# One round's code on TensorE, three places for S and T, and final factors in the reading of a graph-attention block's sums

### What is the reference?

```python
Wh = (h @ W).reshape(n, H, D)                    # H * D = 512
e = leaky_relu(s1[:, None, :] + s2[None, :, :], 0.2)
att = softmax(where(adj[:, :, None] > 0, e, -big), axis=1)
out = einsum('ijh,jhd->ihd', att, Wh)
x = layernorm(x + act(out))                      # act: none, elu, elu
```

### What does the change do?

TensorE's loop goes over all four rounds with one copy of the round; the wait for the last values stands at the head of each round, with a count that steps once a head. S and T have three places each, used in turn. At a block's end VectorE first takes the denominators out of PSUM, times the row factors (4 small operations: product, sum, reciprocal, final factors), then reads the two sums with the final factors, without the denominator's column, and adds them; the separate normalisation is gone. Outside `attend`, the constants of the self loops are made where they are used, in space that is free there (left out here).

```diff
--- before.py
+++ after.py
@@ -673,7 +673,10 @@
     U = 8
     PAIRS = U // 2
     ROUNDS = NC // U
-    HALF = U // 2
+    RING = 3
+
+    USES = [len(range(b, U, RING)) for b in range(RING)]
+    LAST = (U - 1) % RING
     ctx = ExitStack()
     with ctx:
         def sb(name, shape, dt):
@@ -689,27 +692,28 @@
         f1b = [sb(f"f1b{b}", [P, 1, IB], F32) for b in range(2)]
         y = [sb(f"y{k}", [P, IB], I16) for k in range(PAIRS)]
         w = [sb(f"w{b}", [P, IB], I16) for b in range(2)]
-        S = [sb(f"S{b}", [P, IB], BF16) for b in range(2)]
-        T = [sb(f"T{b}", [P, IB], BF16) for b in range(2)]
-        part = sb("part", [P, 2, NB, CPB, D1], F32)
-        res = part[:, 1, :, :, :].rearrange("p n q d -> p (n q d)")[:, 0:CB * D]
+        S = [sb(f"S{b}", [P, IB], BF16) for b in range(RING)]
+        T = [sb(f"T{b}", [P, IB], BF16) for b in range(RING)]
+        part = sb("part", [P, 2, NB, CPB, D], F32)
+        den = sb("den", [P, NB, CPB, 2], F32)
+        scale = sb("scale", [P, NB, CPB, 2], F32)
         rden = sb("rden", [P, NB, CPB], F32)
         acc = ctx.enter_context(nc.psum_tensor(f"acc_{number}", [P, NB, 512], F32))
         mask32 = mask[:, :, :].bitcast(I32)
         sign_byte = [t[:, :].bitcast(I8).rearrange("p (i k) -> p k i", k=2) for t in y]
         low_byte = [t[:, :].bitcast(I8).rearrange("p (i k) -> p k i", k=2)[:, 1, :] for t in w]
+        sums_of = acc[:, :, 0:CPB * 2 * D1].rearrange("p n (q k d) -> p n q k d", q=CPB, k=2)
 
         v_loaded, v_last_loaded = sem("val_loaded"), sem("val_last_loaded")
         f1_loaded = [sem(f"f1_loaded{b}") for b in range(2)]
         y_ready = [sem(f"y_ready{k}") for k in range(PAIRS)]
         z_ready = [sem(f"z_ready{k}") for k in range(PAIRS)]
         w_ready = [sem(f"w_ready{k}") for k in range(PAIRS)]
-        s_ready = [sem(f"s_ready{b}") for b in range(2)]
-        t_ready = [sem(f"t_ready{b}") for b in range(2)]
-        s_used = [sem(f"s_used{b}") for b in range(2)]
-        t_used = [sem(f"t_used{b}") for b in range(2)]
-        act_t_done = sem("act_t_done")
-        acc_read, sum_ready, rden_ready = sem("acc_read"), sem("sum_ready"), sem("rden_ready")
+        s_ready = [sem(f"s_ready{b}") for b in range(RING)]
+        t_ready = [sem(f"t_ready{b}") for b in range(RING)]
+        s_used = [sem(f"s_used{b}") for b in range(RING)]
+        t_used = [sem(f"t_used{b}") for b in range(RING)]
+        acc_read, den_step = sem("acc_read"), sem("den_step")
         res_ready, res_stored = sem("res_ready"), sem("res_stored")
         start_at_one(nc, sems)
         block = ctx.enter_context(nc.Block())
@@ -728,13 +732,12 @@
                     .then_inc(v_last_loaded if q == ROUNDS - 1 else v_loaded, 16)
 
             def next_values(h, m, q):
-                for b in range(2):
-                    sp.wait_ge(t_used[b], ONE + HALF * (m * ROUNDS + q + 1))
+                sp.wait_ge(t_used[LAST], ONE + USES[LAST] * (m * ROUNDS + q + 1))
                 v_load(h + 1, q)
 
             def store(h, ib, m):
                 sp.wait_ge(res_ready, ONE + m + 1)
-                sp.dma_start(out_v[ib][:, :, bass.ds(h * D, D)], res.rearrange("p (c d) -> p c d", c=CB)).then_inc(res_stored, 16)
+                sp.dma_start(out_v[ib][:, :, bass.ds(h * D, D)], part[:, 0, :, :, :].rearrange("p n q d -> p (n q) d")).then_inc(res_stored, 16)
 
             def head(h, first, last):
                 for ib in range(NIB):
@@ -782,9 +785,9 @@
             def t_part(m, jq):
                 h, R, u = m // NIB, m * ROUNDS + jq, U - 1
                 act.wait_ge(w_ready[PAIRS - 1], ONE + R + 1)
-                act.wait_ge(t_used[1], ONE + HALF * R + HALF - 1)
-                nc.scalar.activation(T[1][:, :], low_byte[(PAIRS - 1) % 2], ACT.Relu, scale=ndelta[:, U * jq + u, bass.ds(h, 1)])\
-                    .then_inc(t_ready[1], 1)
+                act.wait_ge(t_used[LAST], ONE + USES[LAST] * (R + 1) - 1)
+                nc.scalar.activation(T[LAST][:, :], low_byte[(PAIRS - 1) % 2], ACT.Relu, scale=ndelta[:, U * jq + u, bass.ds(h, 1)])\
+                    .then_inc(t_ready[LAST], 1)
 
             def rounds(m, s, last):
                 for k in range(AHEAD, PAIRS):
@@ -820,8 +823,8 @@
                     .then_inc(z_ready[k], 1)
 
             def matrices(m, jq, u, words):
-                h, R, b = m // NIB, m * ROUNDS + jq, u % 2
-                n = HALF * R + u // 2
+                h, R, b = m // NIB, m * ROUNDS + jq, u % RING
+                n = USES[b] * R + u // RING
                 dve.wait_ge(s_used[b], ONE + n)
                 nc.vector.tensor_scalar(S[b][:, :], words, 256.0, beta[:, U * jq + u, 0, bass.ds(h, 1)],
                                         ALU.is_ge, ALU.mult).then_inc(s_ready[b], 1)
@@ -837,7 +840,7 @@
             def shift(m, jq, k):
                 R = m * ROUNDS + jq
                 if k == 1:
-                    dve.wait_ge(t_ready[1], ONE + HALF * R)
+                    dve.wait_ge(t_ready[LAST], ONE + USES[LAST] * R)
                 nc.vector.tensor_scalar(w[k % 2][:, :].bitcast(I32), y[k][:, :].bitcast(I32), 8, -16711936,
                                         ALU.logical_shift_left, ALU.bitwise_and).then_inc(w_ready[k], 1)
 
@@ -854,32 +857,33 @@
                     masked(*follows, 0)
                 low_part(m, jq, k)
 
+            def by_chunk(t):
+                return t.rearrange("p (n q) k -> p n q k", q=CPB)
+
+            def read_weights(m):
+                h, ib = m // NIB, m % NIB
+                rows = by_chunk(rowf[:, bass.ds(ib * CB, CB), bass.ds(2 * h, 2)])
+                dve.wait_ge(t_used[LAST], ONE + USES[LAST] * ROUNDS * (m + 1))
+                nc.vector.tensor_tensor(den[:, :, :, :], sums_of[:, :, :, :, D], rows, ALU.mult).then_inc(den_step, 1)
+                dve.wait_ge(den_step, ONE + 4 * m + 1)
+                nc.vector.tensor_tensor(rden[:, :, :], den[:, :, :, 0], den[:, :, :, 1], ALU.add).then_inc(den_step, 1)
+                dve.wait_ge(den_step, ONE + 4 * m + 2)
+                nc.vector.reciprocal(rden[:, :, :], rden[:, :, :]).then_inc(den_step, 1)
+                dve.wait_ge(den_step, ONE + 4 * m + 3)
+                nc.vector.tensor_tensor(scale[:, :, :, :], rows, rden[:, :, :].rearrange("p n (q o) -> p n q o", o=1)
+                                        .to_broadcast([P, NB, CPB, 2]), ALU.mult).then_inc(den_step, 1)
+
             def read_sums(m):
-                h, ib = m // NIB, m % NIB
-                for b in range(2):
-                    dve.wait_ge(t_used[b], ONE + HALF * ROUNDS * (m + 1))
                 dve.wait_ge(res_stored, ONE + 16 * m)
+                dve.wait_ge(den_step, ONE + 4 * m + 4)
                 for k in range(2):
-                    nc.vector.tensor_tensor(part[:, k, :, :, :],
-                                            acc[:, :, 0:CPB * 2 * D1].rearrange("p n (q k d) -> p k n q d", q=CPB, k=2)[:, k],
-                                            rowf[:, bass.ds(ib * CB, CB), bass.ds(2 * h + k, 1)]
-                                            .rearrange("p (n q) o -> p n q o", q=CPB)
-                                            .to_broadcast([P, NB, CPB, D1]), ALU.mult).then_inc(acc_read, 1)
+                    nc.vector.tensor_tensor(part[:, k, :, :, :], sums_of[:, :, :, k, 0:D],
+                                            scale[:, :, :, k:k + 1].to_broadcast([P, NB, CPB, D]), ALU.mult).then_inc(acc_read, 1)
 
             def add_parts(m):
                 dve.wait_ge(acc_read, ONE + 2 * m + 2)
                 nc.vector.tensor_tensor(part[:, 0, :, :, :], part[:, 0, :, :, :], part[:, 1, :, :, :], ALU.add)\
-                    .then_inc(sum_ready, 1)
-
-            def invert(m):
-                dve.wait_ge(sum_ready, ONE + m + 1)
-                nc.vector.reciprocal(rden[:, :, :], part[:, 0, :, :, D]).then_inc(rden_ready, 1)
-
-            def normalise(m):
-                dve.wait_ge(rden_ready, ONE + m + 1)
-                nc.vector.tensor_tensor(res.rearrange("p (n q d) -> p n q d", n=NB, q=CPB), part[:, 0, :, :, 0:D],
-                                        rden[:, :, :].rearrange("p n (q o) -> p n q o", o=1)
-                                        .to_broadcast([P, NB, CPB, D]), ALU.mult).then_inc(res_ready, 1)
+                    .then_inc(res_ready, 1)
 
             def rest_of(m, follows):
                 with dve.Fori(1, ROUNDS - 1) as jq:
@@ -896,64 +900,63 @@
                 high_part(m + 1, 0, 0)
                 shift(m + 1, 0, 0)
                 masked(m + 1, 0, 1)
+                read_weights(m)
                 read_sums(m)
                 low_part(m + 1, 0, 0)
                 add_parts(m)
-                high_part(m + 1, 0, 1)
-                invert(m)
-                shift(m + 1, 0, 1)
-                masked(m + 1, 0, 2)
-                normalise(m)
-                low_part(m + 1, 0, 1)
+                pair(m + 1, 0, 1, None)
                 pair(m + 1, 0, 2, None)
```

(38 more changed lines are left out.)

### What did one profiled run look like?

One profiled execution on the slowest core, in us unless ns is written; L12 is line 12 of the kernel. 1 busy time (PEld: TensorE's weight loads), 2 busy tenths in 40 slices (PEclk: granted clock), 3 DMA queues, 4 the chain that ended last, 5 costly groups with the idle time before them and its releaser, 6 DMA issues. The chain is left out here.

```text
span 4773.5 us, 200621 instructions
## 1 busy us (share of the span) xinstructions
PE 3994.1 (84%) x86306; PEld 3577.4 (75%) x86306; DVE 3876.4 (81%) x6033; ACT 3250.8 (68%) x2323; POOL 226.9 (5%) x104
## 2 busy tenths in 40 slices
PE   4497898989898968899999999958699999999580
PEld 4345898889888933889898998924699999999350
DVE  5436998999999977999999999978577777777657
ACT  5435888889898833999898988834455555565321
POOL 0032000000000024000000000014000000000000
PEclk7698999999999989999999999979899999999785
DMA  8732111111111054111111111044201010100525
GB/s 335 267 134 90 43 28 38 33 47 28 34 33 46 6 209 168 51 38 37 47 28 38 38 37 47 6 168 177 76 18 50 16 53 18 53 13 9 194 109 211
DMA packets 260472, 366.71 MB, mean 77 GB/s; under 512 B 79200, under 2 KB 177504, under 8 KB 251904
## 3 DMA queue, kind: packets, MB, share of 16 engines
q1 hardware_dynamic: 255872, 352.42, 21.8%
q10 hardware_dynamic: 4224, 8.39, 0.5%
HBM read 242.35 MB, written 118.42 MB: 76 GB/s over the span
## 5 line engine op out<-in xcount | busy, mean ns | idle before, releaser
L779 ACT ACTIVATE y<-f1b,f 128x2048 int8<-128x2048 f32 (+1 forms) x1536 | 2494.8, 1707 | 155.8 <-DVE w L841 124.4
L927 PE MATMUL acc<-val,S 128*128 (+2 forms) x40960 | 1837.9, 202 | 33.3 <-DVE S L826 14.0
L927 PE MATMUL acc<-val,T 128*128 (+2 forms) x40960 | 1792.8, 201 | 16.4 <-issue 13.7
L927 PEld LDWEIGHTS acc<-val,S 128*128 128x128 bf16 x40960 | 1655.8, 99 | 80.6 <-issue 41.4
L927 PEld LDWEIGHTS acc<-val,T 128*128 128x128 bf16 x40960 | 1630.9, 99 | 19.8 <-issue 18.1
L819 DVE TENSOR_TENSOR y<-y,mask 128x1024 int32<-128x1024 int32 (+1 forms) x768 | 796.6, 1037 | 36.7 <-ACT y L779 36.6
L786 ACT ACTIVATE T<-w,ndelta 128x2048 bf16<-128x2048 int8 (+1 forms) x192 | 328.5, 1711 | 557.6 <-PE acc L927 403.1
L826 DVE TENSOR_SCALAR S<-y,beta 128x2048 bf16<-128x2048 int16 (+1 forms) x768 | 505.5, 658 | 236.9 <-PE acc L927 235.9
L830 DVE TENSOR_SCALAR T<-y,beta 128x2048 bf16<-128x2048 int16 (+1 forms) x768 | 505.5, 658 | 147.0 <-PE acc L927 146.4
L826 DVE TENSOR_SCALAR S<-w,beta 128x2048 bf16<-128x2048 int16 (+1 forms) x768 | 503.3, 655 | 0.2 <-PE acc L927 0.2
L841 DVE TENSOR_SCALAR w<-y 128x1024 int32<-128x1024 int32 (+1 forms) x768 | 454.6, 592 | 0.0
(11 more groups left out here) (144 smaller groups left out, 1793.6 us busy)
## 6 DMA issues: line engine op xcount, KB each, us to landing
adj_raw<-in_adj SPq DMA_DIRECT2D x32, 2048.0 KB, 9.9
values<-vh SPq DMA_DIRECT2D x64, 520.0 KB, 2.7
val<-values SPq DMA_DIRECT2D x64, 520.0 KB, 4.0
f1b<-f_rows SPq DMA_DIRECT2D x32, 1024.0 KB, 6.6
attended<-part SPq DMA_DIRECT2D x48, 512.0 KB, 3.3
values<-vh SPq DMA_DIRECT2D x32, 516.0 KB, 2.7
val<-values SPq DMA_DIRECT2D x16, 1032.0 KB, 5.5
x<-in_x SPq DMA_DIRECT2D x16, 1024.0 KB, 6.1
```

Source lines behind the costliest of these rows:

```text
L779: nc.scalar.activation(sign_byte[k][:, 1 - byte, :], f1b[s][:, 0, :], ACT.Sign, bias=f12[:, U * jq + 2 * k + byte, bass.ds(H + h, 1)]).the ...
L927: last = nc.tensor.matmul(acc[:, c // CPB, at:at + D1], M[u % 2][:, c * P:(c + 1) * P], val[:, U * jq + u, v0:v0 + D1], start=False, stop= ...
```

### What were the times without the change?

| what | value |
|---|---|
| median of 3 runs | 4776.83 us (4770.67 to 4777.61) |
| profiled execution | 4775.73 us, span 4773.5 us |
| TensorE products / weight loads busy | 3994.1 us (84%) / 3577.4 us (75%) |
| VectorE busy | 3876.4 us (81%) |
| ScalarE busy | 3250.8 us (68%) |
| GpSimd busy | 226.9 us (5%) |

### Did it help?

Run time went down by 1.3%.

The changed kernel takes 4712.62 us (median of 4 runs, 4711.14 to 4715.0) against 4777.22 us for the kernel before: 64.6 us less by the medians; the ratio of the runs is 0.9868, 95% interval 0.9851 to 0.9885. 117 us less were forecast, and the time lies 0.6 us above the range.

A forecast was written before the change was run, and what follows sets the result against it. In the eight-head layers TensorE and VectorE were taken to share the limit. 32 blocks gaining 4.4 us (141 us) less 16 four-head blocks paying 1.5 us (24 us) gave net 117 us: 4660 us, range 4615 to 4712.

The forecast's parts named there:

- the price of the second attention layer: Second eight-head layer: expected to gain 4.4 us a block like the first, within 32 x 4.4 = 141 us.
- the jump back over two copies of a long round: TensorE at eight-head block ends: taken as the issue gap's source, 4.4 us a block; with one copy it should go.
- paid in the four-head layer: Four-head layer: nothing to give back; added chain and some slower restart cost 16 x 1.5 = 24 us.
- 4.4 us of gap a block: TensorE's issue gap at eight-head block ends: 56.6 us over 13 block ends; less 1.1 us, TensorE gains 3.3 us.
- VectorE's 4.7 us a block for S: VectorE at eight-head block ends: 60.8 us waiting for S over 13 block ends, which it can gain.
- the four small operations: Block end, ahead of the reading: three or four small operations make TensorE wait about 1.1 us longer per block.
- the normalisation taken off VectorE: After the reading: VectorE is spared the 1.22 us normalisation, so its own work stays about level.
- The third place: Block end: lets VectorE work on while TensorE restarts and hides part of that restart; within the 4.4 us a block.
- The danger named: Block ends: jump keeps the issue gap, all 48 blocks pay 1.1 us, about 4830 us; slower by over 0.2%: 0.07.

### Why was the prediction wrong?

The forecast was 4660 us and faster. The direction was right; the gain was 64.6 us, not 117, and the failing step was the price of the second attention layer: it was given the same gain as the first, 4.4 us in each of its 16 blocks, and gained 1.15.

**Main cause.** The gain comes in the main from TensorE's round standing once in its loop: that edit alone took the kernel from 4777.9 to 4706.8 us (-71.1 us). Three places for S and T, the two matrices that VectorE makes for TensorE, brought another 38.0 us on top (4668.8 us), and the new end of the block, with the denominators taken ahead of the reading of the sums, gave back 43.8 us (4712.6 us). The order matters somewhat: with the second copy put back into the changed kernel, 47.8 us were lost.

**The gap that went.** At the start of a block TensorE clears its sums with eight small products. In the kernel before it stood 2.3 to 6 us at every block's end of the first attention layer, after two of the eight, for nothing that the profile names. The prediction took that for the jump back over two copies of a long round. That holds: with one copy the gap vanished and the instruction queue moved 21 packets where it had moved 345; with two copies put back into the changed kernel the gap and the 345 packets returned, and the time rose to 4760.4 us. In each of the 15 gaps of the kernel before one such packet moved; the eight gaps without other traffic took 2.3 to 2.8 us, the seven in which 0.8 to 0.9 MB of data moved as well 4.5 to 6 us. The Trainium skill's page "Runtime: NRT & Kernel Launch", section "Instruction fetch mechanics", says that TensorE's instruction memory holds 2048 instructions, that it is refilled in blocks of 16 KiB, and that a taken branch whose target is not in the current window of two pages stalls until it is fetched. The trace is in line with the first two: packets of 16.4 KB, an eight-head round of 512 products with a weight load each, so that two copies are more than 2048 instructions and one is not, and loading in every block only with two. It does not bear out the window of two pages: a loop over one round of more than 1,000 instructions was not loaded anew (21 packets in the whole kernel).

**The step that failed.** The prediction took a gap and VectorE's wait for S, both from a stretch that lies wholly in the first attention layer, and multiplied a gain of 4.4 us by the 32 blocks of two layers. The first layer gained 4.42 us a block (78.10 to 73.68). The second, the same code on the same shapes, gained 1.15 us (74.57 to 73.42), because it had no such gap to lose: its code was loaded about as often (140 packets from 1940 to 3000 us, 139 from 500 to 1500 us in the first), but TensorE's issue gaps there came to 11.3 us from 1940 to 2960 us, 0.8 us a block. Nor did VectorE have 4.4 us to give there: it was busy for 993.6 of those 1020 us, which leaves 1.9 us a block, against 5.7 us in the first layer. That error is worth 16 x (4.4 - 1.15) = 52 us, about the whole of the missing gain (117 - 64.6 = 52.4 us); two smaller misses nearly cancel, 5 us less paid in the four-head layer than forecast and 6 us that the blocks would give and the time does not show. In these kernels the length of the loop decided whether code is loaded; whether the loading is seen depended on where the code lay. The kernel before with 16 small products put once ahead of the first loop, both copies kept, took 4721.9 us: the first layer's block fell to 73.9 us with 331 packets still loaded, and the gaps inside the second layer's blocks grew. Why one place hides the loading and another does not stays open. The block ends of the second layer in the profile of the kernel before, where all eight clearing products run together, already spoke against the forecast.

**The size of the gap.** The prediction got 4.4 us of gap a block by dividing 56.6 us by 13 block ends. That was a misreading: the 56.6 us are 15 waits, and two of them (4.18 and 4.63 us, ahead of the first clearing product) are waits for the reading of the sums that the profile puts under "issue". The gaps alone are 47.8 us, or 3.7 a block. VectorE's 4.7 us a block for S were in the main the same gap seen from the other side: with one copy alone they fell from 60.8 to 6.6 us in 1000 us. That the first layer still gained 4.42 us, near the 4.4 forecast, is partly luck: one copy brought 4.19 us (the wait for the reading went from 3.8 to 3.1 us as well), the third place 1.36, and the new end took 1.13.

**The new end.** The prediction put the four small operations at 1.1 us more waiting for TensorE and took that off the gain. The size was about right: 0.99 us in the second layer (4.11 against 3.12 us), 0.81 us in the four-head layer (3.74 against 2.93 us). The four-head layer paid 1.17 us a block where 1.5 were forecast. That the normalisation taken off VectorE would leave its work about level was right as well, but what little it spared was not won in the eight-head blocks: with the old end and everything else changed VectorE was busy 996.4 of 1000 us and waited 2.7 us for S; with the new end TensorE restarts 1 us later in each block, and VectorE waits 18.6 us in 14 blocks (1.3 us each) for S. So all three layers lost about 1 us a block to the new end: 15 x (1.13 + 0.96 + 1.02) = 47 us by the blocks, 43.8 us by the clock.

**The third place** did what was said of it. With two places and one copy VectorE still waited 6.6 us for S and 12.2 us for T in the 1000 us from 500 to 1500 us; with three places and the same end it waited 2.7 us for S and no wait for T is listed, and the eight-head blocks fell from 73.91 and 73.67 to 72.55 and 72.46 us. The four-head layer did not move (64.97 to 64.93 us). The kernel with three places also makes the constants of the self loops in another place, outside the attention; the blocks alone give 15 x (1.36 + 1.21 + 0.04) = 39 us, so the 38.0 us are not that.

**The other side.** The danger named was that the gap would stay and the kernel come out at 4830 us. The gap did go, but the cost side of that sentence, about 1 us in all 48 blocks, came true.

### What carries over to other kernels?

A gap under "issue" is priced where it stands: before it is multiplied by the number of blocks, the same place wants reading in every stage that runs the code, since two copies of one function need not stall alike; and the idle time of the other engine there bounds what can be won. Count the instructions of a loop and read the instruction queue: the loop that was loaded anew in every pass cost something in each place where it lay, and rolling it up took 71 us off here, where moving it hid part of the cost and shifted the rest. Work moved from the free part of a block into the wait between two engines cost about its full length here (0.8 to 1.0 us for 1.0 us of small operations), though it spared VectorE a normalisation later; the fastest kernel here was the change without its new end.

### What was not expected of the hardware?

The same loop, loaded with some 10 packets in each block, stalled for 2.3 to 6 us at every block's end in one layer and at none in the next, and 16 extra products in a place that costs nothing were worth 56 us (4777.9 to 4721.9 us). The gap can also lie in the middle of a block. In the second layer of the kernel before, TensorE stood 1.93 us in the midst of the 32 products of one T, and VectorE waited for it:

```profile
2215.91 1.45 PE L927 MATMUL acc<-val,T 128*128 x26
...
2219.28 0.51 PE L927 MATMUL acc<-val,T 128*128 x6 [1.93 <-issue]
...
2219.95 0.75 DVE L830 TENSOR_SCALAR T<-y,beta 128x2048 bf16<-128x2048 int16 x1 [2.62 <-PE acc L927]
```
